# Slot tables rebuilt for an interleaved expert-attention layer stack: finer attention statistics, a fused router sum, GpSimd's and VectorE's operations moved against each other

## The chip, the cores and the metric

The kernel runs on one core of a Trainium2 chip. The time is that of the device for one launch, in microseconds; the number given for a kernel is the median of several runs. A profiled execution of the same program gives the trace that is read here. Engines are TensorE (PE, its weight loads PEld), VectorE (DVE), ScalarE (ACT), GpSimd (POOL) and SyncE (SP), which issues most DMAs.

## What is computed

The input x is 16 sequences of 256 tokens with 128 features, in fp32. Six residual blocks run one after the other: a linear layer with a quantised weight, a gated linear attention with two decays a head, the same linear layer again, then "experts", a softmax attention, and "experts" again with the same weights.

```
x = x + 0.5 * L0_ffn(layernorm(x));  x = x + L0_attn(layernorm(x));  x = x + 0.5 * L0_ffn(layernorm(x))
x = x + 0.5 * L1_ffn(layernorm(x));  x = x + L1_attn(layernorm(x));  x = x + 0.5 * L1_ffn(layernorm(x))

def L1_attn(x):      # k, q, v each: projection, bias, layer norm, gain, shift
    attn = softmax(k @ q.T)
    return attn @ v + x

def L1_ffn(src):     # 16 heads of 8 features, then a router over 4 experts
    probs = softmax(q @ k.T * 8 ** -0.5)
    x = layer_norm(src + (probs @ v) @ Wo + bo)
    keys = (x @ router_w + router_b)[..., 0]
    expert = remainder(floor(keys), 4)
    ff = sum over e of where(expert == e, relu(x @ W1[e] + b1[e]) @ W2[e] + b2[e], 0)
    return layer_norm(x + ff)
```

## The kernel before, in words

The 4096 tokens are 32 tiles of 128; four tiles make a pair of sequences (`TP = 4`), and there are eight pairs. The first three blocks (`run_phases`, with the tables `FFN1`, `FFN2` and `LT`) take the first 374.5 us of the trace. The rest is driven by `layers()` of each engine. It works on 16 units: unit c is pair c of the first "experts" block for c below 8 and pair c - 8 of the second one after that. The program walks through 20 stages of 32 slots (`SLOTS_H = 32`). In stage n, slot i of the inner loops is fixed: TensorE's `scores` makes one bank of raw scores for unit n (line 1657) and one bank of final scores for unit n - 1 (line 1651). VectorE's `reduce_max` (line 2170) takes the maxima of the former, ScalarE's exponential (line 1183) the latter, and every fourth slot `weigh` (line 1629) multiplies exponentials with values. Each has two banks, so TensorE's slot i waits for the reduction and the exponential of slot i - 2. Below, "unit n" of the time axis means stage n.

All other work hangs on slots by tables of numbers, which `place_items` (line 110) turns into `DUE`. `BACK` says how many stages after its unit's own an item runs (-1 to 4), `AT` gives the slot in a full stage, `START` the slots of stage -1, `TAIL` those of stages 16 and later. `ATTN` places the softmax attention of pair p at slot 32p + number, so that its work falls in stages 4 to 13. `BANKS`, `FIRST_BANKS` and `LAST_BANKS` name the PSUM bank of each item. On an engine, items run in the order of their slots, and within a slot in the order of the code; nothing else orders them. An item waits on semaphores for its inputs, and everything behind it on that engine waits with it.

The items that matter here, for one unit:

- x_stats, x_moments (VectorE), x_rstd (GpSimd: two operations, `power_off`, line 846), y0 and y1 (ScalarE), x_turn, q, k, v (TensorE), qev, kev (ScalarE). Then q and k are split into three bf16 parts: rest10 and rest11 (GpSimd, line 980), q_mid and k_mid (VectorE casts, line 2305), rest20 and rest21 (GpSimd, line 987). These parts go to DRAM and back by SyncE (`move_parts`, issues at lines 715 and 702), which waits for rest21.
- m0T, max0, m1T, max1: the maxima of the first and the second half, turned and split. SyncE's `move_max` (lines 766 and 770) writes them to DRAM, waits for the landing and loads them into the extra rows of QS. The first final scores of the next stage wait for that load. SyncE's order in a stage is: second half's maxima of the unit before, the parts of the next unit (first half), the first half's maxima, the second half of the parts.
- sums, divide, anT, wo, z, z_stats, z_moments (VectorE, lines 2293, 2082, 2088), z_rstd (GpSimd), zn (ScalarE), xs (GpSimd, lines 995 and 997), key0 to key4 (VectorE's `choose`, lines 2097 and 2100: the router), ranks (TensorE), place0 to place3 (VectorE, ends with POS at line 2145), scatter (GpSimd, line 949), xd, up0 to up6, relu0 to relu6, down0 to down6 (seven blocks of experts: lines 1590, 1165, 1604), take0 and take1 (VectorE, lines 2072 and 2077), gather (GpSimd, line 957), acc, acc_stats, acc_moments (VectorE, line 2289), acc_rstd (GpSimd), en, eg, x_add.
- of the attention: a_raw0 to a_raw3 (VectorE adds the bias, line 2248), a_rawst (12 BN_STATS and the moments, line 2230), a_rawrs (GpSimd, line 1017), a_norm (12 scalings, line 2223), a_vg (GpSimd, lines 1012 and 1014), a_kT, a_s, a_max, a_exp, a_pT, a_av, a_fin.

In the constants (`SETUP_AT`), VectorE builds small tables at slot 12 of stage 0. GpSimd sets `ones` and the padding of the values in slot 0 of stage 0 (lines 935 to 940), behind x_rstd's call.

## Time and profile before

| | |
|---|---|
| median of 3 runs | 1385.53 us (1381.43 to 1387.48) |
| profiled execution, its own time | 1388.31 us |
| its span, first to last instruction | 1386.5 us |
| TensorE busy, mean granted clock | 1101.5 us (79%), 0.896 |
| VectorE busy | 933.9 us (67%) |
| ScalarE busy | 807.7 us (58%) |
| GpSimd busy | 651.9 us (47%) |
| 512 maximum reductions on VectorE | 342.1 us |
| 512 exponentials on ScalarE | 299.5 us |

The rows further down come from five views. The view by windows gives, for a stretch of the span in us, how long each engine was busy and with how many instructions, TensorE's granted clock (1.00 is full), the DMA engines' busy share and GB/s. The view of waits groups idle time of an engine by what ended it. The chain of waits follows the work that ended last backwards from one end of a stretch. The groups by line give count, busy time, mean duration in ns, and the idle time ahead of them with its releaser. The timeline lists an engine's instructions with start and duration. A releaser is the one that came last by the profile.

### The profile page before, as it was taken

To read this page: it belongs to the slowest core of one execution; us is meant where nothing else is said; L and a number is where in the kernel's file an instruction comes from. 1 tells how busy PE (TensorE), PEld (TensorE's weight loads), DVE (VectorE), ACT (ScalarE), POOL (GpSimd) and SP (SyncE) were. 2 spreads that over 40 slices of the span, in tenths; PEclk is the share of its full clock that TensorE was granted. 3 is DMA by queue.
4 is the path that set the end of the run, shared out by engine and by line. 5 is a ranking of instruction groups with operands and counts; after the bars stand their busy time and mean duration, and the time that the engine had idled before them with its cause. 6 is when DMAs were issued, how large, how long until landed. Compare 5 with 4: busy or idle time off the path is not lost.

```text
span 1386.5 us, 29723 instructions
## 1 busy us (share of the span) xinstructions
PE 1101.5 (79%) x10496; PEld 713.0 (51%) x10496; DVE 933.9 (67%) x2961; ACT 807.7 (58%) x1818; POOL 651.9 (47%) x679
## 2 busy tenths in 40 slices
PE   3799999987446669789888888888888887889752
PEld 3576666665312226455555555555455554555552
DVE  6567777766355576778888887778888766674321
ACT  4666565645215557666676766667676666577432
POOL 5434444445532134546555455645646454354452
PEclk9799999997556879989999999999999999899777
DMA  8000000000221224333334233333423344232223
GB/s 274 9 2 2 2 2 1 2 2 1 82 81 48 71 96 139 118 108 97 117 112 130 78 110 112 118 96 112 126 82 106 114 121 141 91 102 91 92 89 88
DMA packets 116338, 116.69 MB, mean 84 GB/s; under 512 B 9289, under 2 KB 100041, under 8 KB 116041
## 3 DMA queue, kind: packets, MB, share of 16 engines
q1 hardware_dynamic: 103336, 76.41, 17.8%
q0 software_dynamic: 11008, 36.81, 8.3%
q8 instruction: 86, 1.41, 0.4%
q10 hardware_dynamic: 1848, 1.57, 0.4%
q14 instruction: 60, 0.48, 0.1%
HBM read 73.01 MB, written 42.15 MB: 83 GB/s over the span
## 4 chain that ended last, share of the span: by engine, by line
PE 36%; DVE 27%; POOL 10%; issue 9%; DMA 6%; ACT 6%; SPq 4%; ACTq 0%; POOLq 0%; DVEq 0%
DVE NM L2170 8%; PE bank L1629 4%; PE bank L1651 4%; PE bank L1590 3%; PE bank L1604 3%; DMA scr_m<-MH 2%; PE bank L1409 2%; DVE st L2082 2%; SPq L715 2%; DVE RAW L2223 2%; PE bank L1351 2%; DVE st L2230 1%; POOL rs L846 1%; PE bank L1421 1%; POOL scr_x L949 1%
## 5 line engine op out<-in xcount | busy, mean ns | idle before, releaser
L2170 DVE TENSOR_REDUCE NM<-bank 128x2 f32<-128x512 f32 x512 | 342.1, 684 | 137.2 <-PE bank L1657 132.8
L1183 ACT ACTIVATE PBS<-bank 128x512 f32<-128x512 f32 x512 | 299.5, 600 | 217.0 <-PE bank L1651 213.9
L1651 PE MATMUL bank<-QS,KS 50*128 50x256 bf16 x1024 | 198.7, 286 | 87.8 <-DVE NM L2170 40.5
L846 POOL TENSOR_TENSOR rs<-ve,half 128x4 f32<-128x4 f32 x80 | 81.6, 1020 | 354.9 <-DVE ve L2091 265.7
L1657 PE MATMUL bank<-KS,QS 48*128 48x256 bf16 x1024 | 204.7, 294 | 17.1 <-DMA KS<-scr_k 8.8
L1651 PEld LDWEIGHTS bank<-QS,KS 50*128 50x128 bf16 x1024 | 63.3, 96 | 223.3 <-issue 106.4
L1629 PE MATMUL bank<-PBS,V 128*32 128x256 f32 x2048 | 151.5, 418 | 0.7 <-ACT PBS L1183 0.7
L949 POOL DMA_INDIRECT scr_x<-XS,POS x64 | 63.6, 994 | 60.5 <-DVE POS L2145 39.5
L1165 ACT ACTIVATE HB<-bank,W 128x128 f32<-128x128 f32 x256 | 73.3, 375 | 32.2 <-PE bank L1590 32.2
L1629 PEld LDWEIGHTS bank<-PBS,V 128*32 128x32 f32 x2048 | 56.6, 116 | 53.5 <-issue 22.6
L1590 PE MATMUL bank<-XT,W 128*128 128x128 f32 x512 | 77.5, 299 | 4.8 <-ACT HB L1165 2.7
L1657 PEld LDWEIGHTS bank<-KS,QS 48*128 48x128 bf16 x1024 | 62.5, 97 | 32.4 <-DVE NM L2170 19.6
L1590 PEld LDWEIGHTS bank<-XT,W 128*128 128x128 f32 x512 | 67.2, 205 | 15.8 <-issue 14.6
L1604 PE MATMUL bank<-W,HB 128*128 128x128 f32 x512 | 74.2, 290 | 0.4 <-ACT XT L1253 0.4
L957 POOL DMA_INDIRECT AC<-scr_y,POS x64 | 61.3, 958 | 26.6 <-issue 18.9
L1604 PEld LDWEIGHTS bank<-W,HB 128*128 128x128 f32 x512 | 64.3, 197 | 10.3 <-issue 9.7
L1165 ACT ACTIVATE HB<-bank,WK 128x128 f32<-128x128 f32 x192 | 54.8, 371 | 21.9 <-PE bank L1590 21.9
L1590 PE MATMUL bank<-XT,WK 128*128 128x128 f32 x384 | 55.4, 288 | 14.5 <-ACT HB L1165 14.5
L1063 ACT ACTIVATE DB<-bank 128x512 f32<-128x512 f32 x64 | 38.0, 594 | 38.8 <-PE bank L1365 38.4
L1590 PEld LDWEIGHTS bank<-XT,WK 128*128 128x128 f32 x384 | 47.1, 193 | 24.6 <-issue 24.6
L1895 DVE TENSOR_TENSOR AB<-DB,bank 128x512 f32<-128x512 f32 x64 | 43.7, 684 | 21.5 <-ACT DB L1063 10.7
L2097 DVE TENSOR_TENSOR Z<-XS,R 128x512 f32<-128x512 f32 x16 | 23.8, 1488 | 45.5 <-POOL XS L997 45.5
(296 smaller groups left out, 2541.1 us busy)
## 6 DMA issues: line engine op xcount, KB each, us to landing
QS<-scr_q SPq DMA_DIRECT2D x64, 192.0 KB
KS<-scr_k SPq DMA_DIRECT2D x60, 192.0 KB
XD<-scr_x SPq DMA_DIRECT2D x16, 448.0 KB
scr_q<-PQ SPq DMA_DIRECT2D x32, 192.0 KB, 2.1
scr_k<-PQ SPq DMA_DIRECT2D x30, 192.0 KB, 2.1
scr_q<-PQ SPq DMA_DIRECT2D x32, 128.0 KB, 1.9
scr_y<-YB SPq DMA_DIRECT2D x16, 256.0 KB, 2.3
scr_k<-PQ SPq DMA_DIRECT2D x30, 128.0 KB, 1.9
```

The lines of the kernel that those rows point to most:

```text
L846: pool.tensor_tensor(rs_[:, :], ve_[:, :], half[:, 0:ve_.shape[1]], ALU.pow).then_inc(rstd_sem, 1)
L949: pool.indirect_dma_start(out=scr_x, out_offset=bass.IndirectOffsetOnAxis(ap=POS[c % 2][:, t:t + 1], axis=0), in_=XS[c % 2][:, t, :], in_o ...
L957: pool.indirect_dma_start(out=AC[:, t, :], out_offset=None, in_=scr_y, in_offset=bass.IndirectOffsetOnAxis(ap=POS[c % 2][:, t:t + 1], axis ...
L1165: last = act.activation(HB[b % 2][:, k, :], up[:, k * P:(k + 1) * P], ACT.Relu, bias=bias)
L1183: act.activation(PB[i % PB_SLOTS][:, :, :], bank[1 + i % 2][:, :].rearrange("p (k t) -> p k t", k=2), ACT.Exp).then_inc(A.e, 1)
L1590: last = pe.matmul(to[:, k * P:(k + 1) * P], w, XT[:, b * P:(b + 1) * P], start=True, stop=True)
L1604: last = pe.matmul(to[:, (b - first) * P:(b - first + 1) * P], HB[b % 2][:, k, :], w, start=(k == 0), stop=(k == CH - 1))
L1629: last = pe.matmul(bank[5][32 * r:32 * r + 32, at:at + T], V1[c % 2][:, v:v + 32], PB[(s0 + r) % PB_SLOTS][:, kt, :], start=(kt == 0 and j ...
L1651: last_s = pe.matmul(bank[1 + s % 2][:, k * T:(k + 1) * T], KS[(n - 1) % 2][r, b, s // 2, k * P:(k + 1) * P], QS[(n - 1) % 2][r, b, s // 2 ...
L1657: last_m = pe.matmul(bank[3 + s % 2][:, k * T:(k + 1) * T], QS[n % 2][r, b, h + k, qt * P:(qt + 1) * P], KS[n % 2][r, b, h + k, :], start= ...
L1895: dve.tensor_tensor(AB[i % 4][:, :].rearrange("p (m j t) -> p m j t", m=TP, j=J0), DB[i % 2][:, :].rearrange("p (m j t) -> p m j t", m=TP, ...
L2170: dve.tensor_reduce(NM[:, 2 * b + qt, h:h + 3:2], bank[3 + i % 2][:, :].rearrange("p (u t) -> p u t", u=2), AX_X, ALU.max, negate=True).th ...
```

## The change

Four things change in the code. First, every table of slots and banks gets new numbers. Stages 0 to 2 have a table of their own (`EARLY`) and so has stage 16 (`LATE`); `TAIL` now begins at stage 17. Second, the attention's `a_rawst` is split: the 12 BN_STATS go to four items a_rst0 to a_rst3 of three each, and `a_rawst` keeps the moments. `a_norm` becomes a_norm0 to a_norm3, three scalings each; TensorE's turn of k and q and GpSimd's a_vg wait for all four. The reciprocal of a_fin is an item of its own, a_rec. Third, the router's product over 128x512 and the reduction behind it become four fused instructions, one a tile, that multiply and sum at once; they are in key0, and key1 only waits. Fourth, `place_items` has more assertions.

Slots of the items that are spoken of, by stage (a number over 31 is in the next stage):

| item | stages 3 to 15, before | stages 3 to 15, now | stages 0 to 2, now |
|---|---|---|---|
| x_rstd | 0 | 0 | 2 |
| q, k | 9, 11 | 11, 12 | 8, 9 |
| rest10, rest11 | 5, 9 | 6, 8 | 4, 9 |
| q_mid, k_mid | 12, 16 | 14, 17 | 9, 11 |
| rest20, rest21 | 15, 16 | 12, 14 | 9, 12 |
| m1T, max1 | 2, 4 | 2, 1 | 7, 6 |
| divide1 | 5 | 7 | 0 |
| z_rstd, xs, key0 | 15, 21, 21 | 14, 16, 22 | 18, 26, 24 |
| acc_moments, acc_rstd | 18, 15 | 21, 17 | - |
| scatter, gather, weights, v1 | 0, 1, 1, 1 | 0, 0, 2, 3 | v1 2 |
| a_rst0 to a_rst3, a_rawst | 11 (one item) | 9, 10, 10, 12, 13 | - |
| a_norm | 16 | 16 (all four) | - |
| take0, down3, a_s0, a_max0 | 23, 24, 21, 23 | 24, 24, 24, 24 | - |

In stages 0 to 2 before, the numbers of the second column held. For the end: in stage 16 up5, up6, down4, down5 and down6 of unit 13 stood at slots 25, 27, 26, 27 and 30 and now stand at 33, 36, 33, 37 and 37. In stage 17, z.15 and acc.13 stood both at slot 12 and now at 7 and 9; ranks.15 stood at slot 30 behind all of unit 14's blocks and now stands at slot 32, with up5, down4, up6, down5 and down6 of unit 14 at slots 35 to 38.

```diff
-AT = {"x_stats": 0, "x_moments": 0, "x_rstd": 0, "y0": 3, "y1": 5, "x_turn": 6, "yt": 7, "q": 9, "qev": 9, "k": 11,
+AT = {"x_stats": 0, "x_moments": 0, "x_rstd": 0, "y0": 2, "y1": 3, "x_turn": 6, "yt": 7, "q": 11, "qev": 11, "k": 12,
...
+EARLY = {"x_stats": 0, "x_moments": 0, "x_rstd": 2, "y0": 2, "y1": 4, "x_turn": 6, "yt": 6, "q": 8, "qev": 7, "k": 9,
...
+LATE = {"x_stats": 12, "x_moments": 5, "x_rstd": 5, "y0": 22, "y1": 23, "x_turn": 0, "yt": 0, "q": 0, "qev": 0,
...
@@ place_items @@
-                slots = START if n < 0 else AT if n < UNITS else TAIL
+                slots = START if n < 0 else EARLY if n < 3 else AT if n < UNITS else LATE if n == UNITS else TAIL
...
@@ GpSimd, layers @@
                     if (p := due("a_vg", g)) is not None:
-                        pool.wait_ge(V.norm12, 2 * p + 2)
+                        pool.wait_ge(V.norm12, 4 * p + 4)
@@ TensorE, attention @@
-                            pe.wait_ge(V.norm12, 2 * p + 1)
+                            pe.wait_ge(V.norm12, 4 * p + 4)
@@ VectorE, choose @@
                         dve.wait_ge(A.x1, c + 1)
-                        dve.tensor_tensor(KP[:, :, :], XS[c % 2][:, :, :], row4("rw"), ALU.mult).then_inc(E.keyed, 1)
+                        for t in range(TP):
+                            last = dve.tensor_tensor_reduce(out=KP[:, t, :], in0=XS[c % 2][:, t, :], in1=row("rw"),
+                                                            scale=1.0, scalar=0.0, op0=ALU.mult, op1=ALU.add,
+                                                            accum_out=key[0][:, t:t + 1])
+                        last.then_inc(E.keyed, 1)
                     if i == 1:
                         dve.wait_ge(E.keyed, c + 1)
-                        link(dve.tensor_reduce(key[0][:, :], KP[:, :, :], AX_X, ALU.add))
@@ VectorE, attention @@
                     if (p := due("a_fin", g)) is not None:
-                        dve.wait_ge(V.e, 4 * p + 4)
-                        dve.reciprocal(rsum[:, :], esum[:, :]).then_inc(V.sumr, 1)
                         dve.wait_ge(V.sumr, p + 1)
...
+                    if (p := due("a_rec", g)) is not None:
+                        dve.wait_ge(V.e, 4 * p + 4)
+                        dve.reciprocal(rsum[:, :], esum[:, :]).then_inc(V.sumr, 1)
...
-                    if (p := due("a_norm", g)) is not None:
-                        dve.wait_ge(V.rstd12, p + 1)
-                        for kinds in ((0, 1), (2,)):
-                            for t in range(TP):
-                                for k in kinds:
-                                    u = 3 * t + k
-                                    last = dve.tensor_scalar(RAW[:, t, k, :], RAW[:, t, k, :], mean12[:, u:u + 1],
-                                                             rs12[:, u:u + 1], ALU.subtract, ALU.mult)
+                    for t in range(TP):
+                        if (p := due(f"a_norm{t}", g)) is not None:
+                            dve.wait_ge(V.rstd12, p + 1)
+                            for k in range(3):
+                                u = 3 * t + k
+                                last = dve.tensor_scalar(RAW[:, t, k, :], RAW[:, t, k, :], mean12[:, u:u + 1],
+                                                         rs12[:, u:u + 1], ALU.subtract, ALU.mult)
                             last.then_inc(V.norm12, 1)
                     if (p := due("a_rawst", g)) is not None:
-                        dve.wait_ge(V.biased, 4 * p + 4)
-                        link = Link(dve, V.link_b, p, 3)
-                        for u in range(12):
-                            last = dve.bn_stats(st12[:, u, :], RAW[:, u // 3, u % 3, :])
-                        link(last)
-
+                        link = Link(dve, V.link_b, p, 6, TP)
+                        dve.wait_ge(V.link_b, 6 * p + TP)
...
+                    for t in range(TP):
+                        if (p := due(f"a_rst{t}", g)) is not None:
+                            dve.wait_ge(V.biased, 4 * p + t + 1)
+                            for k in range(3):
+                                last = dve.bn_stats(st12[:, 3 * t + k, :], RAW[:, t, k, :])
+                            last.then_inc(V.link_b, 1)
```

In the order of instructions, three places show what moves. Lines of the changed kernel are some 43 to 48 higher for the same statement.

GpSimd in a steady stage, before, from z_rstd (`rs2`) on; `rs3` is acc_rstd, `PQ_0` and `PQ_1` are rest20 and rest21, `RAW` is a_vg, `XS1` is xs:

```order
L846 TENSOR_TENSOR rs2<-ve2,half 128x4
L852 TENSOR_TENSOR off1<-minus1,rs2 128x4
L987 TENSOR_TENSOR PQ_0<-qk32_0,PQ_0 128x512
L846 TENSOR_TENSOR rs3<-ve3,half 128x4
L852 TENSOR_TENSOR off2<-minus2,rs3 128x4
L987 TENSOR_TENSOR PQ_1<-qk32_1,PQ_1 128x512
L1012 TENSOR_TENSOR RAW<-RAW,R 128x4x128
L1014 TENSOR_TENSOR RAW<-RAW,R 128x4x128
L995 TENSOR_TENSOR XS1<-Z,R 128x512
L997 TENSOR_TENSOR XS1<-XS1,R 128x512
L1008 TENSOR_TENSOR YR1_1<-Y1_1,R 128x512
```

The same stretch in the changed kernel:

```order
L1030 TENSOR_TENSOR PQ_0<-qk32_0,PQ_0 128x512
L889 TENSOR_TENSOR rs2<-ve2,half 128x4
L895 TENSOR_TENSOR off1<-minus1,rs2 128x4
L1030 TENSOR_TENSOR PQ_1<-qk32_1,PQ_1 128x512
L1038 TENSOR_TENSOR XS1<-Z,R 128x512
L1040 TENSOR_TENSOR XS1<-XS1,R 128x512
L889 TENSOR_TENSOR rs3<-ve3,half 128x4
L895 TENSOR_TENSOR off2<-minus2,rs3 128x4
L1051 TENSOR_TENSOR YR1_1<-Y1_1,R 128x512
L1055 TENSOR_TENSOR RAW<-RAW,R 128x4x128
L1057 TENSOR_TENSOR RAW<-RAW,R 128x4x128
```

acc_rstd moved behind rest21 and xs, and a_vg behind xs and yr.

GpSimd at the opening of stage 0, before; `rs` is x_rstd, `WK` the last operation of the phases ahead:

```order
L866 TENSOR_TENSOR WK<-X,R 128x512 x2
L846 TENSOR_TENSOR rs<-ve,half 128x4
L852 TENSOR_TENSOR off<-minus,rs 128x4
L935 MEMSET ones 2x4096
L937 MEMSET V_0 128x2064
L937 MEMSET V_1 128x2064
L940 MEMSET V_0 128x64
L940 MEMSET V_1 128x64
L966 TENSOR_TENSOR V_0<-VS,R 128x64x8
L980 TENSOR_TENSOR qk_0<-qk_0,PQ 128x512
```

And now:

```order
L909 TENSOR_TENSOR WK<-X,R 128x512 x2
L978 MEMSET ones 2x4096
L980 MEMSET V_0 128x2064
L980 MEMSET V_1 128x2064
L983 MEMSET V_0 128x64
L983 MEMSET V_1 128x64
L889 TENSOR_TENSOR rs<-ve,half 128x4
L895 TENSOR_TENSOR off<-minus,rs 128x4
L1009 TENSOR_TENSOR V_0<-VS,R 128x64x8
L1023 TENSOR_TENSOR qk_0<-qk_0,PQ 128x512
```

The memsets moved ahead of x_rstd.

VectorE in stage 17, before, from unit 14's positions (`POS0`) to the statistics of z.15 and acc.13 (`AC`); `rec1` and `AN` are divide1.15:

```order
L2145 CAST POS0<-spot 128x4
L2156 RECIPROCAL rec1<-bank7 128x32
L2160 TENSOR_TENSOR AN<-bank7,rec1 128x4x32 x2
L2289 TENSOR_TENSOR AC<-XS1,AC 128x512
L2293 TENSOR_TENSOR Z<-bank0,YR1_1 128x512
L2082 BN_STATS st2<-Z 128x6 x4
```

And now, with `YB` for take1.13:

```order
L2191 CAST POS0<-spot 128x4
L2120 TENSOR_TENSOR YB<-bank7,WK 128x384
L2202 RECIPROCAL rec1<-bank7 128x32
L2206 TENSOR_TENSOR AN<-bank7,rec1 128x4x32 x2
L2341 TENSOR_TENSOR Z<-bank7,YR1_1 128x512
L2125 BN_STATS st2<-Z 128x6 x4
L2337 TENSOR_TENSOR AC<-XS1,AC 128x512
```

z.15 and its statistics moved ahead of acc.13, and take1.13 behind the positions.

## Rows read from the trace of the kernel before

**Rows 1.** Windows by unit: stretch: length, busy (instructions) by engine, PEclk, DMA share, GB/s

```profile
374.50:423.60 49.10, 21.71 (x86) 6.61 (x86) 25.55 (x73) 5.37 (x10) 15.54 (x13) 0.57 0.26 84
423.60:467.00 43.40, 27.97 (x268) 11.43 (x264) 24.97 (x52) 23.23 (x44) 8.24 (x8) 0.78 0.19 58
467.00:512.10 45.10, 32.81 (x305) 14.20 (x301) 31.34 (x83) 25.75 (x50) 12.16 (x12) 0.80 0.23 73
512.10:561.40 49.30, 44.28 (x424) 27.14 (x420) 33.83 (x90) 34.54 (x80) 19.06 (x19) 0.92 0.38 122
561.40:617.30 55.90, 44.71 (x422) 27.64 (x420) 40.04 (x117) 35.07 (x83) 28.66 (x29) 0.92 0.37 116
...
737.40:797.40 60.00, 52.29 (x476) 32.45 (x472) 49.52 (x160) 40.65 (x97) 33.45 (x32) 1.00 0.35 109
...
1154.00:1210.20 56.20, 46.33 (x422) 28.39 (x420) 37.86 (x103) 35.80 (x84) 26.36 (x27) 0.87 0.37 116
```

**Rows 2.** Waits of TensorE, 737.4 to 797.4: who <- whom: us, times, longest

```profile
PE bank L1651 <- DVE NM L2170: 2.5, 4, 1.1
PE bank L1590 <- ACT HB L1165: 1.0, 1, 1.0
PE bank L1691 <- DVE RAW L2248: 0.9, 1, 0.9
```

**Rows 3.** Chain of waits, 737 to 798: start us, us, what

```profile
771.68 1.02 POOL rs L846
...
774.07 1.23 POOL RAW L1012
...
777.96 1.28 POOL XS L997
779.27 1.74 DVE Z L2097
```

**Rows 4.** VectorE's groups, 737.4 to 797.4: form xcount | busy us, mean ns | idle before

```profile
L2223 DVE TENSOR_SCALAR RAW<-RAW,mean,rs 128x128 f32<-128x128 f32 x12 | 3.2, 337 | 0.0
...
L2097 DVE TENSOR_TENSOR Z<-XS,R 128x512 f32<-128x512 f32 x1 | 1.7, 1735 | 3.7 <-POOL XS L997 3.7
```

**Rows 5.** Chain of waits, 444 to 467

```profile
445.25 1.17 POOL PQ L987
...
456.98 6.40 DMA scr_m<-MH
...
464.10 2.18 DMA QS<-scr_m
```

**Rows 6.** Timeline of GpSimd, 1180 to 1196: start, us, what [idle before <-releaser]

```profile
1187.37 1.01 POOL L846 TENSOR_TENSOR rs<-ve,half 128x4 f32<-128x4 f32 x1 [5.99 <-DVE ve L2091]
```

**Rows 7.** Timeline of GpSimd, 361 to 398

```profile
376.84 1.02 POOL L846 TENSOR_TENSOR rs<-ve,half 128x4 f32<-128x4 f32 x1 [15.55 <-DVE ve L2091]
...
385.14 0.32 POOL L940 MEMSET V<- 128x64 f32 x2
...
388.56 1.15 POOL L980 TENSOR_TENSOR qk<-qk,PQ 128x512 f32<-128x512 f32 x1 [0.65 <-ACT qk L1222]
...
393.97 1.15 POOL L987 TENSOR_TENSOR PQ<-qk,PQ 128x512 bf16<-128x512 f32 x1 [1.57 <-DVE PQ L2305]
```

**Rows 8.** Timeline of VectorE, 1297 to 1335

```profile
1310.38 0.73 DVE L2289 TENSOR_TENSOR AC<-XS,AC 128x512 f32<-128x512 f32 x1 [10.10 <-DMA AC<-scr_y,POS]
...
1321.06 0.69 DVE L2097 TENSOR_TENSOR Z<-XS,R 128x512 f32<-128x512 f32 x1 [6.25 <-POOL XS L997]
1321.79 0.69 DVE L2100 TENSOR_REDUCE key<-Z 128x4 f32<-128x512 f32 x1
...
1325.25 0.69 DVE L2072 TENSOR_TENSOR YB<-bank,R 128x512 f32<-128x512 f32 x1 [1.64 <-PE bank L1604]
...
1334.24 0.17 DVE L2145 CAST POS<-spot 128x4 int32<-128x4 f32 x1
```

**Rows 9.** Timeline of SyncE, 774 to 800

```profile
791.00 1.34 SPq L770 DMA_DIRECT2D QS<-scr_m  x2
```

More of the change, by code:

```diff
@@ L126, in place_items @@
         assert list(due[name].values()) == sorted(due[name].values()), name
+        assert max(due[name]) < SLOTS_H * (UNITS + 4), name
     when = {(name, c): g for name in due for g, c in due[name].items()}
@@ L2316, in slot @@
                         if (c := due(f"key{k}", g)) is not None:
-                            choose(c, chain(E.link_key, c, 5), k)
+                            choose(c, chain(E.link_key, c, 4), k)
                     if (c := due("divide0", g)) is not None:
```

36 lines of the change are left out of this document (21 added, 15 removed), and 65 rows, old and new, of tables (AT, ATTN, BANKS, EARLY).

## The prediction

> **What bounds the kernel now.** I read the time by unit first. The stretches of [rows 1] are cut at the first maximum reduction of each unit: a start of 374.5 us, which the change doesn't touch, then sixteen units, the last exponentials and a tail. Units 6 to 12 repeat one pattern; the one in [rows 1] takes 60.0 us, with TensorE busy 52.29 at granted clock 1.00 and VectorE 49.52. Neither engine is full: they hold each other up in turns, since TensorE's scores of a slot wait for VectorE's reduction of two slots before. Units 0 to 2 (49.1, 43.4, 45.1 us) have TensorE busy for 21.7 to 32.8 us only, so something else ends them. Unit 3 is near TensorE's work: 44.28 busy of 49.3, 5.0 us idle. Unit 4 has as much work (44.71) and takes 55.9; unit 14, and 13 like it, has 46.33 and takes 56.2.
>
> Then I asked what TensorE waits for inside the steady unit [rows 2]: 2.5 us in four waits for reductions, 1.0 us for a relu, 0.9 us for a bank that a_raw frees late. The chain of that unit [rows 3] shows how VectorE gets late: GpSimd's acc_rstd starts at 771.68, when VectorE's moments are there; rest21 stands behind it and ends at 774.07, then a_vg and xs. XS is done at 779.24; VectorE's router product (key0) waited 3.7 us for it [rows 4] and took 1.74 us.
>
> Last, the ends of the short units. In unit 1, rest21 starts at 445.25 and the maxima's reload flies at 464.10 [rows 5]; the next unit starts at 467. That is a chain of SyncE's stores, loads and round trips of 20 us from rest21's end, and nothing else is late. In unit 14, rest21 stands behind an acc_rstd that waited 5.99 us [rows 6].
>
> **The change, part by part.** The profiled execution took 1388.3 us, 2.8 above the median of the runs shown (1385.5). I sum against the former and take 2.8 off at the end.
>
> *Opening, units 0 to 2.* In unit 0 GpSimd idled 15.55 us before x_rstd at 376.84, and behind it ran memsets until 385.46 ahead of the rest of the q and k chain [rows 7]. With x_rstd at slot 2 the memsets come first, in that idle time. k_mid goes to slot 11 and so leaves the constants (slot 12) behind it; rest21 waited for it until 393.97. rest11 ran at 388.56 and takes 1.15 us, so k_mid's cast can follow and rest21 start near 390: the chain ends **4** us earlier. If the transfers stretch instead, that is 0; if q and k come early too, 5. In units 1 and 2 rest21 goes from slot 16 to 12, k_mid from 16 to 11. A slot lasts 43.4/32 = 1.36 and 45.1/32 = 1.41 us, so four are 5.4 and 5.6 us. What is late next is the other half's maxima (m1T at slot 7, was 2), which SyncE moves before the stores: write and landing from 456.98, then two reloads, the last at 464.10 [rows 5]: 7.8 us with its issue. From slot 7 (9.5 us) that ends at 17.3, where the new rest21 ends too (16.3 + 1.2). In unit 2, divide1 stands in VectorE's slot 0 and waits for TensorE's slot 2, some 1 us. Sum 4 + 5.4 + 4.6 = **14**, between 3 and 18.
>
> *Units 4, 13, 14.* rest21 now stands ahead of acc_rstd and waits only for k_mid at slot 17, some 26 us into the unit, so the chain ends at 47. What bounds them next is TensorE: its work plus the 5.0 us of idle time of unit 3 makes 49.7 for unit 4 and 51.3 for 13 and 14, so 6.2 + 2 x 4.9 = **16.0**. Bounds: 0 (another wait in the chain's place) and 20 (idle time of 3.5).
>
> *Units 5 to 12.* No operation leaves TensorE, so 52.3 us is the floor and 7.7 us the most to be had in each. The statistics stand behind the a_raw of their tile instead of twelve in one go, with the same count; no reduction waits behind all twelve. The scaling has four names but all in slot 16, so its 3.2 us in one go [rows 4] stay. xs moves from slot 21 to 16 and ahead of acc_rstd; key0 (22) then finds it done, and its wait of 3.7 us goes. That wait isn't 3.7 us of time, as TensorE worked through most of it. I take the bank wait (0.9), the relu wait (1.0) and a third of the reductions' 2.5 (0.8): 2.7 us a unit, **21.6** for eight. Ends: 0 and 7.7 a unit. I stay in the lower half because the 5.0 us of idle time of unit 3, where VectorE has far less to do, are what this kernel reaches.
>
> *Router.* One product of 128x512 from two SBUF tensors and one reduction go; four fused instructions of 128x128 come, each with a small second one for its accumulator. Undisturbed the pair is 0.69 + 0.69 [rows 8]; in the steady unit the product took 1735 ns [rows 4], 1.04 us more, beside GpSimd's next operation. No row shows the fused form. Below, it can't beat the product's 0.69; above, four times a scaling of that size (337 ns) and a small cast (0.17) [rows 4, 8] are 2.0. I take 1.7, nearer the latter, whose size it has. Against 1.4 undisturbed and 2.4 now, VectorE gains 0.7 or loses 0.3 us a unit, beside TensorE's work: nothing in the sum. The Trainium skill (VectorE: DVE Perf Modes, the section on the TRN2 errata) speaks against the split: a fixed term per instruction, by its (N+151)/0.96 ns 691 ns for one of 512 and, as an estimate, 4 x 291 = 1163 for four of 128. The row's 0.69 agrees.
>
> *Tail.* Unit 15's places end at 1334.4, since its ranks stand behind all seven blocks of unit 14's experts, and z.15 waited 10.10 us behind acc.13 [rows 8]. Now z.15 is ahead of acc.13, and ranks.15 behind up4 and down3. The moments of z.15 are still behind acc.13, and xs.15 behind GpSimd's weights, so key0.15 stays near 1321. take0 at 1325.3 comes next, then keys, ranks and places, some 2.5 us after its 0.69: POS at 1328.5, **6** earlier. The blocks left over run while scatter and reload go on. Blocks moved from before the last exponential to behind it only change places. Bounds 0 and 9.
>
> Sum 14 + 16.0 + 21.6 + 6 = 57.6; 1388.3 - 57.6 - 2.8 = **1328**.
>
> **The rivals.** *A, steady units stay.* VectorE's in-order queue finds new waits: take0 and a_max0 in slot 24 wait for TensorE's down3 and a_s0 of that slot. Then 21.6 is lost: 1350. For it: both engines' loads hardly change. Against: the 3.7 us wait has a clear cause that goes. *B, the coupling loosens more*, 5.0 us a unit instead of 2.7: 1310. *C, the router's pieces each meet GpSimd.* Behind acc_rstd GpSimd has yr and two a_vg operations, about when key0 runs. Each piece would wait 1.04 us as the product did: 4.2 instead of 1.0, 3.1 x 8 = 25 us more: 1353. The Trainium skill (SBUF — State Buffer, Who interferes with whom) has the rule: a VectorE instruction with two SBUF inputs contends with a GpSimd one that reads SBUF, and the loser is blocked for the whole instruction. 1735 ns beside 0.69 us fits it. *D, slower.* In the steady unit rest21 ends 36.7 us in, and the maxima's reload is issued from 791.00 to 792.34 [rows 9] and takes 2.2 us to land [rows 5], so it is there 3 us before the next unit. k_mid now stands at slot 17 behind the twelve scalings. If rest21 ended only at +43.7, 4 us beyond that slack, each of eight units would be 4 us longer, units 4, 13 and 14 would gain nothing, and opening and tail give 20: 1388.3 + 32 - 20 - 2.8 = 1397. It decides against the kernel from +42.2 on, where 8 x 2.5 eats the 20. Against it: GpSimd's queue ahead of rest21 has lost its wait for acc_rstd. *E, the tables only move waits about*, all terms near 0: 1384.
>
> **How the numbers follow.** Forecast 0.45, A 0.20, B 0.13, C 0.08, D 0.07, E 0.07. The range of 1303 to 1362 holds the forecast, A, B and C with the bounds of opening and tail, 0.86, less their edges. A measurement can tell some 0.5%, 7 us, from no change: faster 0.45 + 0.20 + 0.13 + 0.08 = 0.86, same 0.07 (E), slower 0.07 (D).
>
> **What would show it.** Right: units 0 to 2 near 45, 38 and 40 us; units 4, 13, 14 near 50 to 51 with rest21's end before +30; steady units near 57, VectorE not waiting for XS, TensorE's idle time near 5; the tail's second scatter 6 us closer to its first. Fused pieces of over 500 ns with GpSimd busy show C; a steady unit's first exponential released by the maxima's reload shows D. The forecast is wrong if steady units still take 59 us or more, or if a unit of the opening is as long as before.

## The result and the profile after

The changed kernel took 1300.41 us, median of 4 runs (1297.16 to 1310.11), against 1384.13 us for the kernel before beside it; the ratio is 0.941, with a 95% interval of 0.938 to 0.945. The profiled execution spans 1300.0 us at a mean granted clock of 0.903. The forecast was 1328 with a range of 1303 to 1362: the direction was right, but the time lies below the range, and the gain came out at 84 us instead of 57.6.

| stretch | before | after | forecast gain | gain |
|---|---|---|---|---|
| start | 374.5 | 369.7 | 0 | 4.8 |
| units 0 to 2 | 137.7 | 133.5 | 14 | 4.2 |
| unit 3 | 49.2 | 49.7 | 0 | -0.5 |
| units 4, 13, 14 | 167.5 | 145.0 | 16.0 | 22.5 |
| units 5 to 12 | 481.4 | 430.0 | 21.6 | 51.4 |
| unit 15 | 45.4 | 43.2 | 0 | 2.2 |
| last exponentials and tail | 130.8 | 129.0 | 6 | 1.8 |

The start isn't the change's: over all twenty profiles of this study, with either table, it took 363.8 to 379.2 us. The windows by unit that answer to [rows 1], for units 0, 1, 2, 4 and a steady one:

```profile
369.70:415.40 45.70, 23.91 (x86) 7.50 (x86) 27.19 (x74) 5.43 (x11) 8.21 (x8) 0.54 0.28 90
415.40:457.30 41.90, 28.49 (x268) 11.10 (x264) 25.57 (x53) 23.57 (x44) 8.24 (x8) 0.79 0.20 60
457.30:503.10 45.80, 34.39 (x301) 13.65 (x297) 31.81 (x89) 26.68 (x50) 11.98 (x12) 0.78 0.22 71
...
552.80:601.50 48.70, 43.93 (x432) 26.95 (x428) 37.77 (x124) 35.90 (x83) 28.81 (x29) 0.96 0.43 134
708.70:762.50 53.80, 50.94 (x475) 32.47 (x474) 49.91 (x166) 40.81 (x97) 33.68 (x32) 1.00 0.40 122
```

The steady unit's VectorE is as busy as before (49.9 against 49.5 us) and TensorE's idle time went from 7.7 to 2.9 us. All waits of TensorE in that unit, which answer to [rows 2]:

```profile
PE bank L1694 <- DVE NM L2216: 2.1, 3, 0.8
PE bank L1734 <- DVE AN L2206: 0.3, 1, 0.3
PE bank L1764 <- DVE YB L2120: 0.3, 1, 0.3
PE bank L1694 <- ACT PBS L1226: 0.2, 1, 0.2
```

Beside the rows of [rows 2] the same view of the kernel before has these, which the prediction didn't count. Each is TensorE waiting until another engine has emptied the PSUM bank that it writes next (POS read the ranks, VS the values, PA the attention scores, HB the hidden layer), except the maxima NM:

```profile
PE bank L1710 <- DVE POS L2145: 0.8, 1, 0.8
PE bank L1696 <- ACT VS L1230: 0.7, 1, 0.7
PE bank L1613 <- ACT PA L1274: 0.6, 1, 0.6
PE bank L1673 <- DVE NM L2170: 0.6, 1, 0.6
PE bank L1721 <- ACT HB L1165: 0.5, 1, 0.5
PE bank L1590 <- ACT kqT L1283: 0.2, 1, 0.2
```

With the relu and RAW waits of [rows 2] that makes seven bank waits and 4.8 us a unit before, and one or two of 0.3 us after.

The second reading is by stretches. The steady unit (before from 737.5, after from 708.7) cut at every fourth maximum reduction gives eight windows of four slots. Before:

```profile
737.50:744.40 6.90, 5.93 (x57) 3.85 (x56) 5.72 (x26) 3.57 (x8) 3.46 (x5) 1.00 0.43 148
744.40:750.80 6.40, 5.50 (x47) 2.33 (x46) 5.42 (x13) 3.92 (x9) 4.87 (x6) 1.00 0.20 60
750.80:758.70 7.90, 7.22 (x55) 3.63 (x55) 6.26 (x26) 5.72 (x11) 5.99 (x6) 1.00 0.73 211
758.70:764.20 5.50, 4.82 (x54) 2.97 (x52) 5.40 (x19) 3.31 (x8) 4.45 (x3) 1.00 0.35 134
764.20:773.50 9.30, 7.83 (x73) 5.53 (x70) 8.65 (x31) 7.33 (x20) 3.05 (x5) 1.00 0.00 0
773.50:784.50 11.00, 9.64 (x85) 6.89 (x86) 6.14 (x10) 7.12 (x18) 7.41 (x7) 1.00 0.52 148
784.50:791.50 7.00, 6.46 (x62) 4.58 (x60) 6.24 (x20) 5.37 (x17) 1.94 (x2) 1.00 0.29 112
791.50:797.40 5.90, 4.78 (x56) 2.64 (x54) 5.63 (x22) 4.26 (x10) 2.28 (x2) 1.00 0.21 51
```

After:

```profile
708.70:716.60 7.90, 7.21 (x66) 4.20 (x64) 7.33 (x31) 4.97 (x11) 4.23 (x5) 1.00 0.45 144
716.60:720.50 3.90, 3.78 (x42) 1.67 (x38) 3.74 (x10) 2.88 (x6) 2.92 (x4) 1.00 0.22 65
720.50:725.50 5.00, 4.81 (x38) 2.23 (x38) 5.00 (x16) 3.73 (x7) 3.78 (x5) 1.00 0.62 162
725.50:733.70 8.20, 6.99 (x65) 4.55 (x63) 8.05 (x29) 5.97 (x13) 7.28 (x6) 1.00 0.58 198
733.70:741.70 8.00, 7.64 (x74) 5.41 (x74) 7.96 (x25) 6.71 (x18) 4.31 (x5) 1.00 0.15 44
741.70:747.70 6.00, 6.00 (x62) 4.27 (x59) 5.69 (x23) 5.23 (x15) 5.18 (x7) 1.00 0.66 194
747.70:757.20 9.50, 9.50 (x86) 7.07 (x86) 7.05 (x22) 8.08 (x27) 3.70 (x3) 1.00 0.28 95
757.20:762.50 5.30, 5.00 (x56) 3.08 (x57) 5.09 (x19) 3.24 (x8) 2.29 (x2) 1.00 0.24 57
```

Take in each window the busier of TensorE (first number after the length) and VectorE (third). The eight add up to 54.4 us before and 52.7 after. Most of that difference is TensorE's own busy time, which over the same windows fell from 52.2 to 50.9 us with the same work. What the sum adds to it, because VectorE is the busier one in some windows, was 2.2 us and is 1.8: the two loads lie side by side hardly better than before. What the unit takes beyond the sum, time in which neither of the two had its hands full, was 5.5 us and is 1.1: they hand over with less waiting. By this count 4.4 of the 6.1 us come from hand-overs, 1.3 from TensorE's busy time and some 0.4 from matching loads. That is a way of reading, not yet a cause.

### The profile page after: what moved, and what is told of

It reads as the page before. It is cut to its first block, busy times and chain, and to the rows that moved or that the text cites. A ratio compares the mean times of both kernels' runs of the same rounds, so it can differ in the third digit from the quotient of the medians.

```text
span 1300.0 us, 29810 instructions
## 1 busy us (share of the span) xinstructions
PE 1079.8 (83%) x10496; PEld 704.9 (54%) x10496; DVE 936.3 (72%) x3057; ACT 810.6 (62%) x1818; POOL 653.2 (50%) x679
## 4 chain that ended last, share of the span: by engine, by line
PE 54%; DVE 20%; issue 8%; POOL 6%; ACT 6%; DMA 4%; SPq 1%; ACTq 0%; POOLq 0%; DVEq 0%
PE bank L1694 7%; PE bank L1633 7%; PE bank L1647 7%; PE bank L1672 7%; DVE NM L2216 5%; PE bank L1452 2%; PE bank L1734 2%; PE bank L1394 1%; PE bank L1464 1%; DVE st L2288 1%; DVE dif L2275 1%; PE bank L1739 1%; POOL rs L1060 1%; PE bank L1775 1%; PE bank L1753 1%
## 5 line engine op out<-in xcount | busy, mean ns | idle before, releaser
L1672 PE MATMUL bank<-PBS,V 128*32 128x256 f32 x2048 | 146.3, 406 | 0.2 <-ACT OT L1216 0.2
L1647 PE MATMUL bank<-WK,HB 128*128 128x128 f32 x384 | 54.7, 286 | 0.9 <-ACT HB L1208 0.7
L1023 POOL TENSOR_TENSOR qk<-qk,PQ 128x512 f32<-128x512 f32 x32 | 36.5, 1158 | 34.6 <-ACT qk L1257 31.4
```

Of the source, the lines that this page charges most:

```text
L1647: last = pe.matmul(to[:, (b - first) * P:(b - first + 1) * P], HB[b % 2][:, k, :], w, start=(k == 0), stop=(k == CH - 1))
L1672: last = pe.matmul(bank[5][32 * r:32 * r + 32, at:at + T], V1[c % 2][:, v:v + 32], PB[(s0 + r) % PB_SLOTS][:, kt, :], start=(kt == 0 and j ...
```

## The experiments

All ratios are to the kernel before, run on the same chip. "Unit" is a steady one (5 to 12), by the same cut as above: 59.9 us before, 53.6 in the changed kernel.

**Code or tables?** One run puts the changed code under the old tables, two put the old code's form into the changed kernel.

```diff
 e7: AT, START, TAIL, ATTN, BANKS, LAST_BANKS as before; EARLY = AT; LATE = TAIL
+ "a_rst0..3": 171, "a_rawst": 172, "a_norm0..3": 176, "a_rec": 193
 e3: choose():
- four tensor_tensor_reduce(KP[:, t, :], ..., accum_out=key[0][:, t:t + 1])
+ dve.tensor_tensor(KP, XS, row4("rw"), ALU.mult); dve.tensor_reduce(key[0], KP, AX_X, ALU.add)
 e4: ATTN:
- "a_rst0": 169, "a_rst1": 170, "a_rst2": 170, "a_rst3": 172
+ "a_rst0": 172, "a_rst1": 172, "a_rst2": 172, "a_rst3": 172
```

> The changed kernel's code (statistics and scaling in pieces, reciprocal by itself, router fused) under the tables of the kernel before: the pieces in the slots that the whole had, the reciprocal one slot ahead of a_fin. Theory 1 (the gain is in the tables): steady units 59 to 60 us, total 1375 to 1384. Theory 2 (the code gives part of it: the product that met GpSimd at 1.7 us and its reduction go, and the wait for the reciprocal): 1 to 2 us a unit, total 1355 to 1370.

> The changed kernel with the router's one product of 128x512 and one reduction in place of the four fused pieces. Theory (the router is beside TensorE's work): total within 3 us of 1300, steady units 53.5 to 54. Rival (the fusion carries part of the 6.4 us of a steady unit, since it takes an undisturbed 0.2 us a piece where product and reduction took 2.4 together): 1 to 1.6 us a unit more over sixteen units, total 1312 to 1320.

> The changed kernel with the four pieces of attention's statistics all in slot 12 (172) instead of slots 9, 10, 10 and 12. Theory A (the pieces spread 2.6 us of VectorE work, so that no reduction stands behind all twelve): the twelve in one go make TensorE wait some 1.5 us more for reductions in each of units 4 to 14: total 1308 to 1318. Theory B (the split is nothing, as VectorE has idle time to give): within 3 us of 1300.

The code alone: 1.006 (1.004 to 1.009), unit 60.3 to 61.6. The old router: 0.942 (0.937 to 0.947), unit 53.6. Statistics at once: 0.940 (0.935 to 0.945), unit 53.6. Theory 1, the first theory and theory B hold in what they say of the cause: under the old tables the changed code gains nothing and loses some 7 us, more than theory 1 allowed, under the new ones the router's form and the spread of the statistics make no difference that can be told, and the 84 us come from the tables.

**The opening's own table.** `EARLY = AT` in the changed kernel.

> The changed kernel with the table of stages 0 to 2 replaced by that of stages 3 to 15. Theory: the table of its own for the opening gives what units 0 to 2 gained, 4 us, so total near 1304. Rival: rest21 at slot 14 and xs at 16 in the common table do as much, and the special table costs unit 2 a wait of key0 for xs (slot 26): total 1298 to 1301, unit 2 shorter than 45.8.

It took 0.945 (0.937 to 0.953), and its units 0 to 2 took 135.8 us. One profile of an opening says little: those three units took 127.3 to 133.5 us in the nine profiles that have the table of their own (median 130.1) and 135.3 to 143.4 in the ten that have the old one (median 137.9). So the opening gained about 7.8 us, and by this one profile the common table would leave 2 of them. The total can't tell the theory from its rival, as its interval holds that of the changed kernel (0.938 to 0.945); the units speak for the theory.

**GpSimd's order.** First alone, in the kernel before, then with the cast k_mid behind VectorE's twelve scalings.

```diff
 e1: kernel before, table of stages 0 to 15
- "acc_rstd": 15, "xs": 21
+ "acc_rstd": 17, "xs": 16
 e6: the same, and
- "k_mid": 16
+ "k_mid": 17
```

> The kernel before, with two entries of the table of stages 0 to 15 changed: acc_rstd from slot 15 to 17, behind rest21 (16), and xs from 21 to 16, ahead of it. Theory 1 (GpSimd's queue held the steady units up: acc_rstd ahead of rest21 and xs made key0 late): steady units lose most of what the change gave them, 4 to 6 of the 6.4 us, units 4, 13 and 14 come to 49-50, total near 1384 - 8 x 5 - 20 = 1324. Theory 2 (the gain of the steady units is in where the items of TensorE and VectorE stand, and GpSimd's order matters only where it ends a unit): steady units stay at 58-60 us, units 4, 13, 14 near 50, total near 1384 - 20 = 1364. If VectorE waits for XS no longer and the unit keeps its length, theory 2 holds.

> The kernel before with acc_rstd at 17 and xs at 16 as in the run before, and k_mid moved from 16 to 17, behind the twelve scalings. Theory 1 (the collision made that run slow, and head-of-line blocking by acc_rstd cost the unit time beneath it): the scalings take 3.2 us again, steady units fall from 64.7 to 55 to 57.5, units 4, 13, 14 to 50: total 1320 to 1345. Theory 2 (GpSimd's order is worth nothing in a steady unit; the rest of the tables is): scalings at 3.2 us and steady units at 59 to 60.5, total near 1365. Theory 3 (rest21 later than before ends the unit through the maxima's reload): steady units over 61.

e1 took longer: 1.023 (1.016 to 1.030), unit 64.8. Neither theory had that. In its unit from 678.7 to 743.4 the tile view (count, duration ns least/median/most, first and last start) has the twelve scalings:

```profile
L2225 DVE TENSOR_SCALAR RAW<-RAW,mean,rs x12: 334/336/1416, 707.0 to 711.7; 128x128 f32<-128x128 f32 x12
```

TensorE's timeline shows who waits for them:

```profile
713.88 0.37 PE L1653 MATMUL bank<-QS,KS 50*128 50x256 bf16 x1 [3.16 <-DVE NM L2172]
```

and windows show the clock then:

```profile
707.00:713.00 6.00, 2.91 (x32) 1.74 (x24) 6.00 (x13) 4.52 (x12) 3.78 (x3) 1.00 0.55 163
713.00:720.00 7.00, 6.12 (x30) 5.00 (x31) 4.39 (x18) 2.10 (x6) 4.01 (x6) 0.53 0.44 133
```

The scalings took 6.11 us instead of 3.2 [rows 4]: one met rest21 and two met xs, at up to 1416 ns against 336. TensorE waited 3.16 us for the reduction behind them, and then its granted clock was 0.53, about the lower level of 1.2 GHz, for the next 7 us (a matmul group of eight took 2.07 us instead of 1.1). In the kernel before, the scalings ran from 765.8 to 768.9, and GpSimd sat idle there for 6.1 us, waiting for acc's moments ahead of rest21 [rows 3]:

```profile
771.68 1.01 POOL L846 TENSOR_TENSOR rs<-ve,half 128x4 f32<-128x4 f32 x1 [6.11 <-DVE ve L2091]
```

The wait that the prediction wanted gone had kept GpSimd out of VectorE's way. The Trainium skill (SBUF — State Buffer, Who interferes with whom) says that in a two-port mode a `tensor_scalar` or a cast takes the port pair that VectorE shares with GpSimd, and that a reduction never does. The trace agrees: the scalings and a cast (1.04 us instead of 0.42) grew, and the maximum reductions stay at 0.68 us. These read PSUM, so they say nothing of a reduction from SBUF.

e6 takes nearly all of the collision away: one scaling took 849 ns, the others some 340; 0.998 (0.996 to 1.000), unit 59.9. These are VectorE's waits in it:

```profile
DVE NM L2172 <- PE bank L1659: 4.4, 6, 1.4
DVE YB L2074 <- PE bank L1606: 2.9, 1, 2.9
DVE X L2207 <- DVE rsum L2201: 1.0, 1, 1.0
```

The 3.7 us for XS [rows 4] are gone, and VectorE waits 1.4 us more for reductions and 1.8 more for YB instead. Theory 2 holds: in the old tables that wait was worth nothing. Its total was put near 1365 and came out at 1379.5, since unit 4 took 56.6 us and units 13 and 14 took 54.2 instead of the expected 50: rest21 came early there, and it gave little.

Then the same three items, put back one at a time in the changed kernel:

```diff
 e5: - "k_mid": 17      + "k_mid": 15
 e8: - "xs": 16         + "xs": 21
 e16: - "a_vg": 182     + "a_vg": 177
```

> The changed kernel with k_mid at slot 15 instead of 17 in stages 3 to 15, so that GpSimd's rest21 comes while VectorE does the twelve scalings of slot 16, as it did in the run with GpSimd's order alone (there the twelve took 6.0 us instead of 3.2, and TensorE then waited 3.2 us and lost its full clock for 6 us). Theory 1 (what matters is that GpSimd is silent while VectorE scales; k_mid behind the scalings keeps it so): scalings of over 1 us appear, a steady unit takes 56 to 60 us, total 1320 to 1350. Theory 2 (the slot of k_mid is of no weight; the collision of that run came from xs): 53 to 54 us, total within 4 us of 1300.

> The changed kernel with xs back at slot 21 in stages 3 to 15, behind acc_rstd (17), which waits for the moments of slot 21, while key0 stays at 22. Theory 1 (key0's wait for XS was a cause of the steady unit's length, worth more than the 2.7 us I gave it): VectorE waits over 3 us for XS again and the unit takes 57 to 60 us: total 1330 to 1365. Theory 2 (the wait is covered by TensorE's queued work): VectorE waits, the unit takes under 55 us: total 1300 to 1312.

> The changed kernel with a_vg (two GpSimd operations on attention's values) at slot 17 instead of 22, so behind acc_rstd's wait in another order and ahead of xs's successors. Theory 1 (GpSimd's order matters only where VectorE waits for it): steady units 53.6 to 54 us, total within 4 us of 1300. Theory 2 (the two operations meet VectorE's SBUF work, of the moments and stats of slots 18 to 21, and delay acc_rstd): 0.5 to 2 us a unit more, total 1306 to 1325.

e5: 0.957 (0.954 to 0.960), unit 55.2 to 57.1, theory 1: rest21 ran into the scalings again (longest 1183 ns). e16: 0.940 (0.936 to 0.944), unit 53.6 for most: nothing. e8: 1.001 (0.999 to 1.003), unit 59.5 to 61.2, which takes back the whole gain. Two of its waits, and the four pieces of the router, in the unit from 664.4:

```profile
PE bank L1777 <- DVE AN L2208: 4.2, 1, 4.2
DVE Z L2143 <- POOL XS L1042: 3.1, 1, 3.1
```

```profile
L2143 DVE CUSTOM_DVE_ANT_0 Z<-XS,R x4: 280/1338/1348, 703.3 to 706.1; 128x128 f32<-128x128 f32 x4
```

The 6.5 us aren't the wait for XS alone. xs now comes behind acc_rstd, so the router's pieces start when GpSimd goes on with yr and a_vg, and three of the four take 1.34 us: rival C of the prediction, with three pieces instead of four. key0 takes 4.1 us, where it took 2.0 in the changed kernel. VectorE's divide (AN) stands behind it, TensorE waits 4.2 us for that, and its granted clock is 0.72 over the next 11.6 us (seen one unit later, from 769.1). So under one table the removal of the wait gave nothing, and under the other its return cost 6.5 us, with the collisions and the clock in it; no run tells the three apart.

**Banks.** Two tables can be read for this without a trace: for each item of TensorE, which item used its bank last, and in which slot the other engine empties it. I counted the items that take a bank in the slot of that emptying or the next one: 12 in the kernel before, 7 in the changed one. The count of the first expectation below (4) left out some; by the count used later it is 7.

```diff
 e9: kernel before, 13 bank numbers of the changed kernel
+ BANKS |= {"x_turn": 0, "v": 6, "m0T": 6, "anT": 7, "wo": 7, "xd0": 0, "up1": 0, "a_turn": 6,
+           "a_proj2": 6, "a_kT0": 0, "a_kT1": 0, "a_pT1": 7, "a_av": 7}
 e11: kernel before
+ "up4": 24, "relu4": 24, "a_exp1": 187, "a_pT0": 188, "a_pc0": 188
+ BANKS |= {"a_av": 7, "wo": 7, "x_turn": 0, "a_pT0": 0}
 e12: e11 with "acc_rstd": 17, "xs": 16, "k_mid": 17
 e14: slots of e12
+ BANKS |= {"k": 7, "up0": 0, "a_proj0": 6, "a_proj1": 0, "a_kT0": 0, "wo": 7, "a_pT0": 0}
 e15: e14 with "acc_rstd", "xs", "k_mid" as before
 e18: slots of e12
+ BANKS |= {"x_turn": 0, "v": 7}
```

> The kernel before with the changed kernel's numbers of PSUM banks for 13 of TensorE's groups of stages before the tail, slots as before. In the steady unit of before TensorE waits 4.8 us in seven waits for a bank that another engine frees late (POS 0.8, RAW 0.9, VS 0.7, HB 1.0 and 0.5, PA 0.6, kqT 0.2), against 0.3 us in the changed kernel. By the two tables, an item of TensorE takes its bank within a slot of the item that frees it 12 times a unit in the kernel before, 4 times in the changed one, and 14 times with these banks in the slots of before. Theory 1 (banks and slots work only together): bank waits of 3 us or more stay, steady units 58.5 to 61 us, total 1370 to 1395. Theory 2 (the banks by themselves give it): under 57 us a unit, total under 1360.

> The kernel before with only the tightest bank handovers taken apart: up4 and relu4 from slot 23 to 24, a_exp1 from 30 to 27, a_pT0 and a_pc0 from 26 to 28, and four bank numbers (a_av 7, wo 7, x_turn 0, a_pT0 0). GpSimd's order stays as before. Theory 1 (TensorE's waits for banks are the 4.8 us that set the unit): POS, RAW, VS, HB and PA waits go, 4 us of them, steady units 55.5 to 57 us, units 4, 13 and 14 unchanged: total 1345 to 1360. Theory 2 (VectorE's late key0 and its own chain hold the unit at 59.9 as soon as the banks don't): the waits go and come back as waits for VectorE's reductions, steady units 58.5 to 60, total 1375 to 1385.

> The same, with GpSimd's order of the run with k_mid late (acc_rstd 17, xs 16, k_mid 17). Theory 1 (banks alone): as the run without it, within 0.5 us a unit. Theory 2 (both causes hold the unit, so that neither alone gives anything and both together do): steady units 54.5 to 57 us where each alone leaves 59 to 60; total 1335 to 1360.

> The kernel before with GpSimd's order (acc_rstd 17, xs 16, k_mid 17), up4 and relu4 at 24, a_exp1 at 27, a_pT0 and a_pc0 at 28, and bank numbers found by counting: k 7, up0 0, a_proj0 6, a_proj1 0, a_kT0 0, wo 7, a_pT0 0. By its tables 7 of TensorE's items take a bank within a slot of the item that frees it, as in the changed kernel, against 12 before and 12 in the run with four handovers taken apart. Theory 1 (tight handovers hold the unit): TensorE's idle time falls from 7.7 us to 3.5 to 5.5, the steady unit to 55.5 to 57.5, total 1335 to 1360. Theory 2 (the order of the work on VectorE holds it: in the kernel before its 19 us of SBUF work in slots 10 to 18 come in one piece): 59 to 60.5 us whatever the banks, total near 1380.

> The same without GpSimd's order: acc_rstd 15, xs 21 and k_mid 16 as before. Theory 1 (tight handovers alone hold the unit): within 0.5 us a unit of the run with that order, and units 4, 13 and 14 stay at 55 to 57: total 20 us more. Theory 2 (both hold it): VectorE waits for XS, 59 to 61.5 us a unit, total 1380 to 1400.

> The kernel before with GpSimd's order (acc_rstd 17, xs 16, k_mid 17), up4 and relu4 at 24, a_exp1 at 27, a_pT0 and a_pc0 at 28, and two bank numbers: x_turn 0, v 7. In the kernel before TensorE's waits for banks are 4.8 us a unit; this takes away those of RAW (0.9), VS (0.7), HB (1.0 and 0.5) and PA (0.6), and puts none behind a late evacuation by VectorE. Theory 1 (these waits hold the unit): 3 us or more less idle time of TensorE, steady units 55.5 to 57.5 us, total 1335 to 1360. Theory 2 (VectorE's work stands in one piece in slots 10 to 18, 19 us of it, and TensorE's time there waits for it whatever the banks): the bank waits go and waits for reductions or for evacuations by VectorE come in their place, steady units 59 to 60.5 us, total 1370 to 1385.

e9: 1.046 (1.039 to 1.054), unit 67.9: bank numbers in slots they weren't made for cost 8 us, more than its theory 1 allowed. e11: 1.017 (1.010 to 1.025), unit 61.6, which neither of its theories had. e12: 1.002 (0.999 to 1.005), unit 60.2, so theory 2, that both causes together hold the unit, fails in this form, and so does theory 1, as it isn't e11's length; the POS, RAW and VS waits had gone, and others had come (the bank for OT 1.05 us, for YT 0.53, for XD 0.79, and one behind MH 0.56). e14 and e15: 1.042 (1.038 to 1.047) and 1.040 (1.035 to 1.044), unit 68.1 and 67.8. My count had taken the banks of the turned maxima as free at once, while VectorE empties them two slots later. TensorE waited 2.10 us for one and 4.80 for the other. The timeline of TensorE in e14 has the latter:

```profile
792.70 1.08 PE L1694 MATMUL bank<-W,RAW 128*128 128x128 f32 x4 [4.80 <-DVE MH L2065]
```

and the window around it has the clock:

```profile
784.00:799.20 15.20, 10.39 (x73) 7.87 (x74) 9.14 (x31) 7.40 (x19) 9.87 (x11) 0.78 0.35 104
```

So these two say nothing on their theories; they show two badly placed banks and the clock costing 8 us. The Trainium skill (Perfetto Trace Analysis, Matmuls) asks for independent groups to rotate through banks so that emptying one overlaps the next; these rows show the price where a group takes a bank that VectorE empties late. e18 is the clean one: 0.995 (0.993 to 0.998), unit 59.6. The RAW, VS and PA waits are gone, 2.2 us; but TensorE's scores wait 3.5 us for reductions instead of 2.5 [rows 2], 1.37 us for one of them, and the bank waits that stayed grew, so that its idle time is 7.7 us as before:

```profile
PE bank L1654 <- DVE NM L2173: 3.5, 4, 1.4
...
PE bank L1593 <- ACT HB L1168: 1.2, 2, 0.8
...
PE bank L1713 <- DVE POS L2148: 0.8, 1, 0.8
```

Theory 1 wanted 3 us less idle time, and theory 2's signs are there: under the old placement these bank waits were no more worth their length than VectorE's wait for XS. That VectorE's work in one piece is the reason, as theory 2 says, isn't shown by it. The reverse, two hand-overs made tight and one product and its use put together in the changed kernel:

```diff
 e13: - "up4": 24, "relu4": 24, "a_exp1": 187, "a_rec": 187   + 23, 23, 190, 191
 e17: - "a_av": 193, "a_fin": 192                             + 194, 194
```

> The changed kernel with two bank handovers made tight again: up4 and relu4 from slot 24 to 23 in stages 3 to 15 (up4 takes bank 6 one slot after up3, which relu3 frees), and a_exp1 from 27 to 30, a_rec from 27 to 31 (ranks takes bank 0 a slot later). Theory 1 (such waits add up in the unit): 1.0 us for up4 and 0.6 us for ranks come back as waits of TensorE and the steady unit takes 55.0 to 55.4 us, total 1312 to 1320. Theory 2 (TensorE catches up in the next wait for a reduction): the waits are there, the unit stays under 54.3 us, total within 6 us of 1300.

> The changed kernel with a_av and a_fin together in slot 2 of the next unit (194) as in the kernel before, instead of slots 1 and 0. VectorE waited 1.0 us for this product in the kernel before and 0.3 us in the changed one, and TensorE's sums1 (slot 3) then takes bank 7 a slot after a_fin frees it. Theory 1 (each such handover adds what it waits): 0.7 to 1.5 us a unit, total 1308 to 1318. Theory 2 (slack takes it): within 0.3 us a unit, total within 4 us of 1300.

e13: 0.949 (0.944 to 0.953), unit 54.5. Two waits are back, in TensorE's timeline:

```profile
745.17 1.13 PE L1635 MATMUL bank<-XT,WK 128*128 128x128 f32 x8 [0.79 <-ACT HB L1210]
...
760.13 0.17 PE L1658 MATMUL bank<-hot,below 128*128 128x20 bf16 x1 [0.27 <-ACT PA L1319]
```

Of their 1.06 us the unit shows 0.9: theory 1 by its mechanism, with two thirds of the size that I expected. e17: 0.940 (0.936 to 0.945), unit 53.6: two new waits (1.52 and 0.40) stood there and three for reductions shrank from 2.1 to 0.5 us. Theory 2.

**Where VectorE's work stands.** No TensorE item and no bank moves, only VectorE's.

```diff
 e20: changed kernel
- "acc": 18, "acc_stats": 19, "acc_moments": 21, "copy0": 19, "a_rst0": 169, "a_rst1": 170, "a_rst2": 170
+ "acc": 15, "acc_stats": 16, "acc_moments": 17, "copy0": 17, "a_rst0": 172, "a_rst1": 172, "a_rst2": 172
```

> The changed kernel with VectorE's work of slots 8 to 23 bunched as in the kernel before: all twelve statistics in slot 12 (instead of 9, 10, 10, 12), acc, its statistics and its moments at 15, 16 and 17 (instead of 18, 19, 21), copy0 at 17 (19). No bank number and no item of TensorE moves. VectorE's work by fours of slots from 8 to 23 becomes 3.3, 8.9, 8.3, 4.0 us (now 5.1, 6.6, 8.0, 4.8), beside TensorE's 4.8, 7.0, 7.6, 6.0. Theory 1 (where VectorE's work stands in fours of slots with more than TensorE's, the unit pays the difference, and gets it back nowhere): 1.9 + 0.7 us more, steady units 55.5 to 56.5, total 1318 to 1328. Theory 2 (a coupling of two slots and the queues in front of the engines take it up): under 54.5 us, total under 1308.

0.963 (0.955 to 0.971), 1333.4 us, unit 57.0, 3.4 us more. Slots 12 to 19 of the unit from 716.8, again by fours:

```profile
733.00:742.90 9.90, 8.35 (x74) 5.34 (x74) 9.76 (x38) 7.21 (x16) 8.67 (x8) 1.00 0.51 173
742.90:751.80 8.90, 5.55 (x57) 3.73 (x56) 8.79 (x31) 5.12 (x14) 4.29 (x5) 1.00 0.13 39
```

VectorE fills both windows; TensorE had 5.55 us of work to 8.79 in the second and waited 2.25 and 1.10 us for reductions. Over all eight windows the busier engine sums to 55.9 us, 3.1 more than in the changed kernel, and the rest is 1.1 as there. Theory 1 holds by its mechanism, with unit and total beyond what it said; VectorE's busy time, 0.7 us longer since other operations of it met GpSimd, is a part of that. But the expectation was wrong to call this bunching that of the kernel before. There the statistics of acc stand at 18 and not 16, its moments at 18 and not 17, copy0 at 18 and the twelve statistics at 11. The windows say the same: beyond TensorE's own busy time the sum is 5.1 us here and was 2.2 in the kernel before. So e20 shows what a bad placement of VectorE's work costs in the new tables, and not that the old tables lost this much by it.

## Why the prediction was right or wrong

*Units 5 to 12: the step that failed.* "I take the bank wait (0.9), the relu wait (1.0) and a third of the reductions' 2.5 (0.8): 2.7 us a unit". The unit lost 6.4. Two things were wrong in it. The list was short: with the same view read to its end there were seven bank waits of 4.8 us, and a floor made from "5.0 us of idle time of unit 3" was none, since the unit now idles 2.9. And single waits were priced one by one. The runs show that they can't be: taking away VectorE's 3.7 us for XS gave 0 (e6), taking away 2.2 us of bank waits as well gave 0.3 (e18), and either one brought back into the new table cost 6.5 (e8, with collisions) or 0.9 (e13). Under the old tables something else was always next. What the unit lost instead is the time in which neither engine had its hands full, 4.4 of 6.1 us by the windows, and it is the tables as a whole that gave it (e7 against the changed kernel). Under the new tables VectorE's work moved by a few slots costs 3.4 us (e20), k_mid too early 2 to 3.5 (e5) and xs too late 6.5 (e8); these sum to more than the gain, so none of them is its share of it. That "the 3.7 us wait has a clear cause that goes" was no argument. "52.3 us is the floor" failed too: TensorE's busy time was 50.9 with the same instructions. Why it fell by 1.3 us wasn't found; the ends of its matmuls are modelled.

*Rival B* (5.0 us a unit) had the nearer number, and would still have given 1310. *Rival D* had named k_mid behind the scalings as the danger. It was the remedy: at 738.44 rest21 waited 2.74 us for it and so kept clear of the scalings (734.3 to 737.4), beside which only the small power of z ran. Moved to slot 15 it cost 2 to 3.5 us a unit (e5). *Rival C* came for one piece of four, and for three of four in e8. *Rivals A and E* are out.

*Units 4, 13, 14* came to 48.7, 48.6 and 47.7 us, near the 50 to 51 of the forecast, and rest21 was early as argued (in unit 4 at 577.74, 24.9 us in; TensorE idled 4.8). But "what bounds them next is TensorE" is a second step that failed. In unit 4 of the kernel before TensorE waited once for the maxima's reload:

```profile
PE bank L1651 <- DMA QS<-scr_m: 3.1, 1, 3.1
```

e6 has rest21 in unit 4 at 27.8 us, the wait for the reload is gone, and the unit still takes 56.6 us, as waits for reductions grew from 5.3 us to this:

```profile
PE bank L1653 <- DVE NM L2172: 7.7, 8, 1.9
```

In e6, under the old tables, this repair gave 1 to 2 us in units 13 and 14 and none in unit 4; the rest of the gain came with the new ones, and that the term was near is in part luck. It was 22.5 instead of 16.0, most of the difference in unit 14, where TensorE's granted clock was 0.96 and no longer 0.87 [rows 1], so that it was busy for 43.3 us instead of 46.3.

*Opening.* 4.2 us by the profiles compared, 7.8 by medians over all runs, instead of 14. Unit 0 gave 3.4 us of the 4 that I took, unit 1 gave 1.5 of 5.4, and unit 2 was 0.7 longer instead of 4.6 shorter; "as long as before" was one of the prediction's own signs of being wrong. Unit 1's chain, as in [rows 5]:

```profile
434.10 1.17 POOL PQ L1030
...
440.98 3.70 DMA scr_k<-PQ
...
447.80 6.00 DMA scr_m<-MH
```

rest21 started 18.7 us into the unit and not 16.3: slots don't last the same, and q, k and their casts run at their own pace; the granted clock in these 18.7 us was 0.62. The stores' landing then took 3.70 us. Unit 2 ended elsewhere: its xs, put at slot 26, kept key0 waiting until 493.1 us. A slot number times the mean length of a slot was the wrong measure.

*Router.* I took 1.7 us for the four pieces. In the steady unit they took 2.0, where one met GpSimd (1351 ns), and their starts lie 0.21 us apart undisturbed, 0.86 for all four against 1.36 for product and reduction in e3. "Nothing in the sum" held (e3). The Trainium skill's formula for an fp32 sum of two tensors (VectorE: DVE Perf Modes, the TRN2 errata) gives 291 ns for a piece, and an undisturbed one did last 288; the sum of four that I made of it (1163) is too high here, as each starts before the last has ended.

*Tail.* 1.8 instead of 6. z.15 no longer stands behind acc.13, as said, but its moments do: key0.15 waited 7.6 us for XS at 1236.8, and the second scatter came 32.2 us after the first (35.8 before), 3.6 closer and not 6. The first itself came 7 us after the last exponential and not 2, as unit 14's ranks stand behind the moved blocks.

What stays open: which items hold the old unit at 59.9, and how much of the 6.4 us belongs to placement, bank numbers and order each. No run from the old tables got below 59.6, and the old table of attention can't stand beside the new one of the units, or the reverse, without another set of bank numbers, so the two weren't tried apart. No variant beat the changed kernel.
